# Cross-attention with two heads per unit in separate 64-row groups of TensorE, head after head

### What is the reference?

```python
q = split_heads(x_normed @ Wq + lora_q)
k = split_heads(ctx[:746] @ Wk + lora_k);  v = split_heads(ctx[:746] @ Wv + lora_v)
s = einsum('bhid,bhjd->bhij', q, k) * 64 ** -0.5
out = einsum('bhij,bhjd->bhid', softmax(s), v)
# the last four context rows have keys and values of their own and a softmax of their own
out = out + attention(q, ctx[746:] @ Wk_ipa, ctx[746:] @ Wv_ipa)
x = x + out @ Wo + bo + lora_o
x = x + experts(layernorm(x))        # 8 experts, 2 chosen for each row
```

### What was edited?

A unit is now a pair of heads for one query tile, where it was one head for one query tile. Q has no zeros any more: head a of the pair sits in rows 64a to 64a+63, and its score matmuls use those 64 rows alone. All six matmuls of head 0 are issued, then the six of head 1, then one signal is given. The special columns get their maximum, shift, exponential and sum for both heads together, the exponential with no sum of its own. Scores of the next unit stand first in a slot of TensorE; values of a whole pair follow in even slots. The turned copies hold four chunks of 112 columns of either head for one query tile. The schedule of the projections is laid out anew.

```diff
+UNITS = PAIRS * QT
 def batch_schedule():
-    own = prep + pair(0) + values(0) + pair(1)[:1]
-    per_head = [rest[3 * k:3 * k + 3] for k in range(HEADS)]
-    after = {13: prologue[:8], 14: prologue[8:13], 15: prologue[13:]}
+    own = ctx + v0[:1] + keys(0) + xs + query(0) + v0[1:] + keys(1)
+    for s in range(PAIRS - 2):
+        v = values(s // 2 + 1)[s % 2 * 3:s % 2 * 3 + 3]
+        slots.append([[], take(query(s + 1)), take(v[:1]), []])
+        slots.append([take(v[1:]), take(keys(s + 2)[:1]), take(keys(s + 2)[1:]), []])
+    ahead = [[[], p[0:2], p[2:4], []],
+             [p[4:6], p[6:7], p[7:8], p[8:9]],
+             [[], p[9:11], p[11:12], p[12:14]],
+             [p[14:16], p[16:17], p[17:18], p[18:19]]]
+    slots += [[[], last_query, [], []], [[], [], [], []], [[], [], [], []], [[], [], [], []]]
...
-        Q = sb("Q", [P, 2, 2, 2, N], F32R)
+        Q = sb("Q", [P, 2, 2, N], F32R)
...
             # ScalarE
-            def exponentials(b, k, q):
-                act.wait_ge(max_ready, scores_unit(b, k, q) + 1)
-                for i, (a, e) in enumerate(((2, KH), (0, 2))):
-                    last = nc.scalar.activation(prob[:, k % 2, q, :, a:e], ps_s[:, q, :, a:e], ACT.Exp,
-                                                bias=nmax[:, k % 2, q, i:i + 1], accum_out=sums[:, k % 2, q, i:i + 1])
-                last.then_inc(exp_done, 1)
+            def ipa_exponentials(b, u):
+                act.wait_ge(ishift_ready, unit_no(b, u) + 1)
+                nc.scalar.activation(iexp[:, u % 2], ishift[:, u % 2], ACT.Exp).then_inc(iexp_done, 1)
+            def exponentials(b, u, a):
+                act.wait_ge(max_ready, 2 * unit_no(b, u) + (a + 1))
+                nc.scalar.activation(prob[:, u % 2, a, :, 2:KH], ps_s[:, a, :, 2:KH], ACT.Exp,
+                                     bias=nmax[:, u % 2, 0, a:a + 1], accum_out=sums[:, u % 2, 0, a:a + 1]).then_inc(exp_done, 1)
...
+                for u in range(UNITS):
+                    at, more, nxt = slot(b, u, last)
                     if more:
+                        ipa_exponentials(*nxt)
+                    if u % 2:
+                        high(b, at[0][:1])
                     if more:
+                        for a in range(2):
+                            exponentials(*nxt, a)
+                    high(b, at[0][1:] if u % 2 else at[0])
+                    turned_part(b, u, 0)
+                    high(b, at[1])
+                    turned_part(b, u, 1)
...
             # VectorE
+            def maxima(b, u):
+                dve.wait_ge(scores_ready, unit_no(b, u) + 1)
+                i = u % 2
+                nc.vector.tensor_reduce(nmax[:, i, 1], ps_s[:, :, :, 0:2], AX.XY, ALU.max, negate=True).then_inc(imax_ready, 1)
+                nc.vector.tensor_reduce(nmax[:, i, 0, 0:1], ps_s[:, 0, :, 2:KH], AX.XY, ALU.max, negate=True).then_inc(max_ready, 1)
+                dve.wait_ge(imax_ready, unit_no(b, u) + 1)
+                nc.vector.tensor_tensor(ishift[:, i], ps_s[:, :, :, 0:2], nmax[:, i, 1]...to_broadcast((TQ, 2, 2, 2)), ALU.add).then_inc(ishift_ready, 1)
+                nc.vector.tensor_reduce(nmax[:, i, 0, 1:2], ps_s[:, 1, :, 2:KH], AX.XY, ALU.max, negate=True).then_inc(max_ready, 1)
+                dve.wait_ge(iexp_done, unit_no(b, u) + 1)
+                nc.vector.tensor_reduce(sums[:, i, 1], iexp[:, i], AX.XY, ALU.add).then_inc(isum_ready, 1)
...
             # TensorE
-                if not first:
-                    pe.wait_ge(exp_done, scores_unit(b, k, q) - 1)
-                for h in range(2):
-                    for i, (a, m) in enumerate(passes):
-                        mm = nc.tensor.matmul(ps_s[:, q, h, 0:KHP], Q[:, s % 2, a, k % 2, q * TQ:(q + 1) * TQ], K[:, s % 2, m, h, :],
-                                              start=(i == 0), stop=(i == 2))
+                if not first:
+                    pe.wait_ge(exp_done, 2 * unit_no(b, u))
+                for a in range(2):
+                    r = slice(a * DH, (a + 1) * DH)
+                    for h in range(2):
+                        for i, (x, m) in enumerate(passes):
+                            mm = nc.tensor.matmul(ps_s[:, a, h, 0:KHP], Q[r, s % 2, x, q * TQ:(q + 1) * TQ], K[r, s % 2, m, h, :],
+                                                  start=(i == 0), stop=(i == 2))
                 mm.then_inc(scores_ready, 1)
...
-                for k in range(HEADS):
-                    turn(b, k, 0)
-                    project(b, at[0], ahead)
-                        score(*nxt, 0)
-                    project(b, at[1], ahead)
-                        score(*nxt, 1)
-                    turn(b, k, 1)
-                    project(b, at[2], ahead)
-                        values(b, k - 1)
-                    project(b, at[3], ahead)
-                    turn(b, k, 2)
-                    project(b, at[4] + at[5], ahead)
-                values(b, HEADS - 1)
+                for u in range(UNITS):
+                        score(*nxt)
+                    if u % 2 == 0 and u > 0:
+                        values(b, u // 2 - 1)
+                    project(b, at[0])
+                    turn(b, u, 0)
+                    project(b, at[1])
+                    turn(b, u, 1)
+                    project(b, at[2])
+                    turn(b, u, 2)
+                    project(b, at[3])
+                values(b, PAIRS - 1)
```

More of the change, by code:

```diff
@@ L319, in batch_schedule, with take @@
 def batch_schedule():
-    prep = [("ctx", c) for c in range(KCN)] + [("x", q) for q in range(QT)]
-    pair = lambda s: [("k", s, 0), ("k", s, 1), ("q", s)]
+    ctx = [("ctx", c) for c in range(KCN)]
+    xs = [("x", q) for q in range(QT)]
+    keys = lambda s: [("k", s, 0), ("k", s, 1)]
+    query = lambda s: [("q", s)]
     values = lambda g: [("v", g, c) for c in range(KCN)]
-    own = prep + pair(0) + values(0) + pair(1)[:1]
[L327 to L334, removed]
-    per_head = [rest[3 * k:3 * k + 3] for k in range(HEADS)]
-    after = {13: prologue[:8], 14: prologue[8:13], 15: prologue[13:]}
-    return prologue, per_head, after
+    v0 = values(0)
+    own = ctx + v0[:1] + keys(0) + xs + query(0) + v0[1:] + keys(1)
+    order = []
+    def take(items):
+        order.extend(items)
+        return [(len(order) - len(items) + i, what) for i, what in enumerate(items)]
+    prologue = take(own)
+    slots = []
+    for s in range(PAIRS - 2):
+        v = values(s // 2 + 1)[s % 2 * 3:s % 2 * 3 + 3]
+        slots.append([[], take(query(s + 1)), take(v[:1]), []])
+        slots.append([take(v[1:]), take(keys(s + 2)[:1]), take(keys(s + 2)[1:]), []])
+    last_query = take(query(PAIRS - 1))
+    assert len(order) == GROUPS
+    p = prologue
+    ahead = [[[], p[0:2], p[2:4], []],
[3 more added lines that the diff above has]
+    slots += [[[], last_query, [], []], [[], [], [], []], [[], [], [], []], [[], [], [], []]]
+    ahead = [[[], [], [], []]] * (UNITS - 4) + ahead
+    return prologue, slots, ahead, {what: n for n, what in enumerate(order)}
 def attend(nc, dram, const):
@@ L406, in group_no, with unit_no, slot @@
             return b * GROUPS + (n + GROUPS * ahead)
[L408 to L420, removed]
+        def unit_no(b, u):
+            return b * UNITS + u
+        def slot(b, u, last):
+            more = u + 1 < UNITS or not last
+            nxt = (b, u + 1) if u + 1 < UNITS else (b + 1, 0)
+            ahead = [[], [], [], []] if last else aheads[u]
+            return [([(n, w, 0) for n, w in now] + [(n, w, 1) for n, w in then]) for now, then in zip(slots[u], ahead)], more, nxt
+        start_groups = [(n, w, 0) for n, w in prologue]
         def each_batch(engine, first, body):
@@ L509, in vipa_rows, with normalise, shared @@
                                         one[:].rearrange("p (o u) -> p o u", o=1).to_broadcast((2, 2, VH * 2 * DH)), ALU.mult).then_inc(vipa_used, 1)
[L511 to L519, removed]
+            def normalise(b, u):
+                i = u % 2
+                pool.wait_ge(rsum_ready, unit_no(b, u) + 1)
+                nc.gpsimd.tensor_tensor(prob[:, i, :, :, 0:2], iexp[:, i],
+                                        rsum[:, i, 1].rearrange("p (a o u) -> p a o u", o=1, u=1).to_broadcast((TQ, 2, 2, 2)), ALU.mult)
+                for a in range(2):
+                    p = prob[:, i, a, :, 2:KH]
+                    last = nc.gpsimd.tensor_scalar(p, p, rsum[:, i, 0, a:a + 1], 1.0, ALU.mult, ALU.mult)
+                last.then_inc(prob_ready, 1)
+            def shared(b, groups):
+                for n, what, ahead in groups:
                     if what[0] == "k" and what[2] == 0:
                         kipa_columns(b, n, what[1], ahead)
-            def value_rows(b, todo, ahead):
-                for n, what in todo:
                     if what[0] == "v" and what[2] == KCN - 1:
@@ L529, in first @@
                 pool.wait_ge(cleared, 2)
[L530 to L533, removed]
+                shared(0, start_groups)
```

(162 more changed lines are left out.)

83 lines of the change are left out of this document (33 added, 50 removed).

### What does the profiler show before the change?

The page is one execution under the profiler, slowest core; times in us unless marked ns, Lnnn a source line. Parts: engine busy times, 40 slices in busy tenths (PEclk is TensorE's granted clock), DMA queues, the critical chain, the costliest instruction groups (busy, mean ns, idle before and its releaser), DMA issues. The chain is left out here.

```text
span 2028.8 us, 33905 instructions
## 1 busy us (share of the span) xinstructions
PE 1749.2 (86%) x11205; PEld 1600.4 (79%) x11206; DVE 1050.9 (52%) x2294; ACT 878.5 (43%) x2315; POOL 678.9 (33%) x809
## 2 busy tenths in 40 slices
PE   4289999999999999999999999879608899999980
PEld 3189899899899899999999999857507788888770
DVE  2556766766766766766766767565511122111114
ACT  2246656656656656656656656532301122121110
POOL 1123223223223223223223323212166665336506
PEclk9589999999999999999999999989759999999995
DMA  6561001001001001001001000077245332233119
GB/s 195 164 234 40 8 7 40 8 9 38 9 10 39 6 13 36 6 13 36 6 17 32 6 8 8 8 231 216 64 150 204 138 134 80 91 130 134 37 42 290
DMA packets 79927, 149.06 MB, mean 73 GB/s; under 512 B 8368, under 2 KB 45888, under 8 KB 79728
## 3 DMA queue, kind: packets, MB, share of 16 engines
q1 hardware_dynamic: 67168, 103.44, 15.6%
q0 software_dynamic: 10688, 43.00, 6.1%
q10 hardware_dynamic: 1904, 0.56, 0.1%
HBM read 97.17 MB, written 46.14 MB: 71 GB/s over the span
## 5 line engine op out<-in xcount | busy, mean ns | idle before, releaser
L575 ACT ACTIVATE prob<-ps_s,nmax 112x746 f32<-112x746 f32 (+1 forms) x512 | 291.7, 581 | 228.4 <-DVE nmax L657 228.4
L767 PE MATMUL ps_s<-K,Q 128*112 128x376 f32 x1536 | 300.4, 344 | 16.6 <-DVE Q L647 15.9
L515 POOL TENSOR_TENSOR prob<-prob,rsum 112x4 f32<-112x4 f32 x256 | 51.7, 202 | 746.4 <-DVE rsum L662 746.4
L1563 PE MATMUL ps_h<-w,x_slotsT 128*128 128x512 f32 x1152 | 274.8, 397 | 12.4 <-POOL w L1464 10.5
L675 DVE TENSOR_TENSOR pT_l<-ps_t,pT_h 125x448 fp32r<-125x448 f32 x384 | 239.7, 624 | 80.1 <-ACT pT_h L586 69.3
L767 PEld LDWEIGHTS ps_s<-K,Q 128*112 128x112 f32 x1536 | 258.2, 178 | 27.2 <-issue 23.8
L657 DVE TENSOR_REDUCE nmax<-ps_s 112x1 f32<-112x746 f32 (+1 forms) x512 | 251.9, 541 | 26.0 <-PE ps_s L767 24.6
L1563 PEld LDWEIGHTS ps_h<-w,x_slotsT 128*128 128x128 f32 x1152 | 217.5, 191 | 58.0 <-issue 11.2
L780 PE MATMUL ps_t<-ident,prob 112*125 112x112 f32 x1536 | 232.5, 274 | 28.5 <-DVE pT_l L675 16.6
L780 PEld LDWEIGHTS ps_t<-ident,prob 112*125 112x125 f32 x1536 | 210.3, 190 | 38.4 <-DVE pT_l L675 21.8
L516 POOL TENSOR_SCALAR prob<-prob,rsum 112x746 f32<-112x746 f32 x256 | 230.3, 900 | 0.0
(11 more groups left out here) (202 smaller groups left out, 3219.5 us busy)
## 6 DMA issues: line engine op xcount, KB each, us to landing
stage<-in_L_ffn_c_fc POOLq DMA_DIRECT2D x6, 3072.0 KB, 11.4
slots_scratch<-zero SPq DMA_DIRECT2D x1, 15104.0 KB, 48.4
stage<-in_L_ffn_c_proj POOLq DMA_DIRECT2D x6, 1536.0 KB, 7.4
x_slots<-slots_scratch SPq DMA_DIRECT2D x34, 256.0 KB, 2.7
slots_scratch<-y SPq DMA_DIRECT2D x32, 256.0 KB, 2.1
oT_scratch<-oT SPq DMA_DIRECT2D x64, 112.0 KB, 1.7
o_raw<-oT_scratch SPq DMA_DIRECT2D x8, 896.0 KB, 8.7
stage<-in_L_ffn_c_fc SPq DMA_DIRECT2D x2, 3072.0 KB, 11.9
```

Source lines behind the costliest of these rows:

```text
L575: last = nc.scalar.activation(prob[:, k % 2, q, :, a:e], ps_s[:, q, :, a:e], ACT.Exp, bias=nmax[:, k % 2, q, i:i + 1], accum_out=sums[:, k ...
L767: mm = nc.tensor.matmul(ps_s[:, q, h, 0:KHP], Q[:, s % 2, a, k % 2, q * TQ:(q + 1) * TQ], K[:, s % 2, m, h, :], start=(i == 0), stop=(i == 2))
L1563: mm = nc.tensor.matmul(ps_h[:, j], xT[:, a, c], W1[buf][:, m, c, j * 512:(j + 1) * 512], start=(n == 0), stop=(n == 3 * XC - 1))
```

### What were the times without the change?

| what | value |
|---|---|
| time, median of 3 | 2031.05 us (2029.64 to 2036.3) |
| span of the profiled execution | 2028.8 us |
| PE busy | 1749.2 us (86%) |
| DVE busy | 1050.9 us (52%) |
| ACT busy | 878.5 us (43%) |
| POOL busy | 678.9 us (33%) |
| score matmuls (L767), busy on PE | 300.4 us, 1,536 of them |
| maxima (L657), busy on DVE | 251.9 us, 512 of them |
| exponentials (L575), busy on ACT | 291.7 us, 512 of them |

### Did it help?

Change in run time: +3.7%.

The changed kernel takes 2107.14 us (median of 4, 2105.07 to 2112.04); the kernel before took 2031.01 on the same chip. The ratio is 1.0374, with a 95% interval of 1.0352 to 1.0397: slower by 76 us.

What follows compares the result with a forecast made beforehand. TensorE was taken to bound the attention stage. A pair loses about 2.5 us, minus 0.35 of overlap and 0.9 of present waits: 1.2 us, times 64 is 77, taken as 60: 2090 us, between 2015 and 2145.

Steps and rivals of the forecast that it cites:

- That TensorE bounds the stage: Attention stage: TensorE busy 570.81 of 600 us at full clock, so better order could win about 5% of waits.
- only the sixth and the seventh score matmul can overlap: Scores of a unit: only these neighbours lie in different row groups, at most 0.17 us a unit, 22 us over 128.
- The chain from the end of the scores to the second turn: Maxima 2.2 us, last exponential 1.1, turned copy 0.5, subtraction 0.6, hand-overs 0.4: 4.8 us.
- What TensorE waits for it: TensorE idle ahead of the second turn: about 0.5 us in even slots, about 1.5 to 2 in odd ones.
- the two value copies: ScalarE in odd slots: they stand in the way too, within the idle time of about 1.5 to 2 us.
- The 0.4 us at the third turn of even slots: Third turn of even slots: another 0.4 us lost.
- the forecast took 0.9: Waits that a pair has in the kernel before, subtracted from the pair's loss: 0.9 us.
- the work at the batch's end covers some of the loss: Batch's end: fillers may cover some of the 77 us, so 60 us was taken.

### Why was the prediction right, and where it was off?

**The outcome and its cause.** The forecast was 2090 us, between 2015 and 2145, slower with a chance of 0.74. The measured time is 2107.1 us, 76 over the 2031.0 of the kernel before. The outcome came as forecast; that the number came so near is luck, as several terms were off and offset each other. The main cause is the wait of TensorE for the copies out of its one bank of turned probabilities: the new order puts the exponentials of both heads ahead of the first copy on ScalarE and leaves too little work for TensorE meanwhile. With these copies cut to 16 of 448 columns in both kernels, the attention stage, 72.4 us longer after the change, became 5.0 us shorter (1226.1 against 1231.1). Moving one exponential behind the first copy, in every second slot alone, took 55 us off (2051.5). (A slot is the time from one start of a unit's scores to the next; a batch has 16, 0 to 15. A turn is a set of four transposes; a unit has three.)

**That TensorE bounds the stage, and that time saved on it counts: right.** With all 128 rows used again for each score matmul, the changed kernel took 2166.1 us, 59 more. From first to last start the scores then took 1.96 us and not 1.40. Not all of the 59 us are the row groups': that kernel also copies and subtracts Q twice, which adds 0.37 us of wait to most even slots, and the row groups have a cost of their own, told next.

**That only the sixth and the seventh score matmul can overlap, 0.17 us a unit and 22 us in all: wrong.** The starts in the trace show the second head beginning 7 ns after the third matmul of the first head, and from there two streams, each in steps of 0.17 us behind its first. The records don't name the rows of a matmul; that these are the two heads is read from two things: the first step of a stream is 0.26 us, and such a step occurs twice, and with full rows the middle of the row of starts has steps of 0.17 alone. The saving is 0.56 us a unit. What the forecast had at nothing are the borders between the scores of 64 rows and matmuls of more rows: 0.35 us a unit, by the steps into and out of the scores with and without row groups. So 0.21 us a unit is left, 27 us in all, near the 22 of the forecast by luck. The Trainium skill, in "TensorE: Matmul & The Clock Gate", section "The mechanism", says that matmuls on different row groups run at the same time but begin and end strictly in program order. By that order the second head could not begin before the sixth matmul of the first. The measured starts differ, and they decide. On the same page, the section "Measured speedup vs the span model" of the Trainium skill counts about 4 ns of issue for each further tile of the array, and here the trace agrees: with the heads issued in turn they begin 3 ns apart.

**The chain from the end of the scores to the second turn, 4.8 us: right.** It measured 4.83 us in an odd slot.

**What TensorE waits for it, 0.5 us in even and 1.5 to 2 in odd slots: too much.** In even slots the values of a pair, a turn and the query fill the time, and the second turn waits 0.1 us at most. In odd slots it is 0.66 us, since the two value copies, which the forecast added on top of the chain, are mostly hidden in it. The 0.4 us at the third turn of even slots is there (0.36). So a pair of slots in the middle of a batch waited 1.1 us and not 2.5. With the slower first steps behind these waits (0.3) and the borders (0.7), less the overlap (1.1) and the wait of 0.5 us ahead of the scores, for the query projection, that the kernel before had (the forecast took 0.9), it grew by 0.46 us (17.57 to 18.03) and not by 1.2.

**That the work at the batch's end covers some of the loss: wrong, the ends cost most.** The forecast lowered 77 us to 60 for it. But in slots 12 to 15 and 0 short transposes or nothing stand between some of the turns: these slots grew by 4.5 us a batch, 54.5 to 59.0, and slot 13 alone by 3.1. Two waits of 1.3 and 1.2 us, one for the turned context of the next batch and one for a turned copy, come close together there, and after them the granted clock was 0.50 for 3.4 us. The last batch, which has no projections of a next one to fill in, grew by 20 us, 151.9 to 171.7; 11.6 of them lie behind the start of its last scores, where TensorE waits 1.3 us for the copies turn after turn.

The total came near because the errors offset each other. In the middle the forecast lost 0.74 us a pair too much (1.2 less 0.46), 36 us over six pairs in each of eight batches; at the ends it lacked the 4.5 us of each change of batch and most of the 20 us of the last one.

**The lower clock.** The changed kernel runs at a granted clock of 0.97 in the middle of the stage, where it was 1.00. The clock falls at the batches' ends, and its price can be read there. Slot 13 took 10.94 us in the one batch in which it ran at full clock, 12.5 at 0.86 and 13.8 at 0.75: 12 us over the first seven batches. Slot 0 took 8.67 us at full clock in the last batch and 8.8 to 10.6 in the others, with 3 to 10 us at 0.50: another 8. So by this estimate some 20 of the 76 us come through the clock, not counting the last batch's end. The waits are still the main cause: in the middle of the batches both kernels run at full clock, and there moving one exponential took 0.76 us off a pair of slots, 36 us in all; and in slot 13 the clock no longer fell once it was moved.

**The order of the heads, for itself.** With the heads' score matmuls issued in turn the kernel took 2051.8 us: all twelve begin within 0.95 us. So the head-by-head order costs 55 us against issuing in turn. Even the better order stayed 0.9% (0.7 to 1.1) above the kernel before; the waits for the copies remained in it (79.1 us between 250 and 1350, 58.6 in the changed kernel).

**What stays open.** Why the second head starts just at the third matmul of the first was not tried, nor what makes up the 0.35 us at the borders. Both repairs together, the heads in turn and the copy ahead, were not run.

### What carries over to other kernels?

When a reorder puts work of the next step ahead of a copy that frees the only bank of a ping-pong between two engines, count, slot by slot, the work that the waiting engine has until the copy ends, and do it for the first and last slots of a loop too, where the fillers are other ones. A saving on the bounding engine and a new wait on it are of the same size easily; each has to be measured by undoing it alone, and the undoing has to be checked for work of its own. And where two streams of matmuls use different rows of the array, issue them in turn, and count the steps into and out of such a block, which here took back more than half of what the overlap saved.

### What did the runs show of the hardware?

Two matmuls of 64 rows in different row groups run at the same time, at the pace of one: 376 columns each in steps of 0.17 us for both. This happens even where six matmuls of one group are issued ahead of six of the other, from the third on: 1.40 us from first to last start, against 1.96 with all rows in use and 0.95 with the two in turn. Between such a block and matmuls of more rows the steps are longer: 0.20 us into it and 0.26 and 0.21 out of it, where the same steps with all rows in use are 0.04, 0.17 and 0.11.
